# One layer norm for two, and query products ahead of the low part, in a four-layer attention and expert kernel

## The chip, the cores and the metric

The kernel runs on one core of one Trainium2 chip. The metric is the time of one execution on the device in microseconds (us), as the median of several runs. A core has a matrix engine (TensorE, PE in the profile), a vector engine (VectorE, DVE), a scalar engine (ScalarE, ACT), a general engine (GpSimd, POOL) and SyncE (SP), which here only issues DMAs. Each works through its own instructions in order; they wait for one another on semaphores.

## The reference, cut to what matters

Four layers act on `x` (2 batches x 256 tokens x 128 channels, float32), each with a cross attention to `ctx_1024` (2 x 512 x 128) and a block of experts. Both take a layer norm of `x`, and both are added to `x` with a gate. The fourth attention normalises its input once more, with the same epsilon of 1e-5, and with a scale and a shift per channel:

```python
def _layernorm(x, axis=-1, eps=1e-05):
    m = jnp.mean(x, axis=axis, keepdims=True)
    v = jnp.var(x, axis=axis, keepdims=True)
    return (x - m) / jnp.sqrt(v + eps)
...
    xn = _layernorm(x, ln_gamma, ln_beta)          # inside the fourth attention
    q = (xn @ w_q).reshape(B, SQ, NUM_HEADS, DIM_HEAD)
    scores = jnp.einsum('bqhd,bkhd->bhqk', q * SCALE, k)
...
x = x + jnp.tanh(g_xattn[3]) * _L3_xattn_ref(_layernorm(x, axis=-1), ctx_1024, ...)
```

If v is the variance of a row of `x`, the first norm leaves a row with mean 0 and variance v / (v + eps). The second norm then divides by the root of v / (v + eps) + eps. The product of both is (x - m) / sqrt(v (1 + eps) + eps^2).

## The kernel before, in words

All tensors fit on chip; tokens stand as 4 tiles of 128 partitions, and as 128 channels x 512 tokens once transposed. Matrix products are taken in float16 with each operand split into a high and a low half (`xh`, `xl`; `WH`, `WL`): W x is the sum of WH xh, WL xh and WH xl. Scores add two products: the high part of the queries (`TQ`) times the stacked high and low keys (`LK`), and the low part of the queries (`LQ`) times the same.

The first, second and fourth layer (a = 0, 1, 3 in the code) are wide: 16 heads of 64, worked through in 8 pairs of heads by a loop of which `pair` is the body. The third (a = 2, `narrow_attention`) has heads of 8. Each layer starts in the same way, by hand-written order and semaphores:

- VectorE takes the moments of `x` (L1437 statistics, L1439 aggregation, L1441 variance plus epsilon). GpSimd raises the result to -1/2 (`rsqrt`, L437). VectorE subtracts and multiplies (`standardise`, L1447, four instructions, one per tile).
- TensorE transposes the four tiles (`transpose_tokens`, L574). Before and behind them it runs matmuls whose result nobody reads (`keep_warm`, L566).
- ScalarE copies the transposed tokens to `xh` (L1207) and, in the first and fourth layer, to `xnT` in float32 (L1211; in the fourth both copies apply scale and shift). VectorE subtracts: `xl` (`tokens_lo`, L1471).
- TensorE waits for `xl` and then takes the query products of the first two heads (`first_queries`, L601): three products for each head, each as a pair of matmuls for the two halves of a bank. In the third layer this is `narrow_project(2)` (L579), three matmuls into one bank.
- ScalarE copies the high part of the queries (`first_queries_hi`, L1242; third layer `narrow_hi`, L1287), VectorE the low part (`first_queries_lo`, L1500), both for two heads one after the other.
- TensorE takes the first scores (L628 with `TQ`, L629 with `LQ`); `scores` waits for `LQ` ahead of both. VectorE takes the row maxima (`maxima`, L1510 or L1507), ScalarE the exponentials, and the loop over pairs begins.

The keys of the first pair are made beside this: ScalarE writes their high part, VectorE their low part (`keys_lo`, L1483 or L1480, for batch 0 and batch 1). In the second layer VectorE does batch 1 behind `tokens_lo`; in the fourth it does it inside the second norm, which runs on `xn` itself, with its own moments, its own `rsqrt` on GpSimd and its own `standardise`. In the fourth layer GpSimd goes on from its last `rsqrt` to `split_third_shared` (L384 and L386, four instructions that split weights of the later expert block), and from there to the loop.

Of the kernel before, what the change touches and what calls it, by code (L numbers as in the profile page):

```python
# [27 lines left out]
NT = B * QT  # L28
# [30 lines left out]
def flamingo_layers(nc, io, out):  # L59
    ctx = ExitStack()  # L60
    with ctx:
# [156 lines left out]
        def PT_of(b, hh):  # L218
# [14 lines left out]
        d_f = [sem(f"d_f{f}") for f in range(LAYERS)]  # L233
        names = """s_const s_hi0 s_ctxh s_ctxl s_split s_split0 s_tg s_x s_mv s_rs s_mv2 s_rs2 s_xn s_xn2 s_xt s_xc s_xh s_xl
            s_k s_kh s_kl s_q s_tq s_q0 s_lq s_qd s_v s_ve s_S s_max s_exp s_rc s_pn s_T s_tea s_ted s_PV s_ot s_op s_yb
# [130 lines left out]
        def _(pool):  # L366
# [138 lines left out]
            for a in range(LAYERS):  # L505
                rsqrt(s["s_mv"], s["s_rs"], LNS[2 * a] + 1)
                if a == 0:

                    split_first(2)
                if a == 3:  # L510
                    rsqrt(s["s_mv2"], s["s_rs2"], 1)
                if a == 0:
# [49 lines left out]
        def _(pe):  # L562
# [32 lines left out]
            def first_queries(a):  # L595

                for hh in range(2):
                    h, l = (W[:, Q_OFF + hh * HD:Q_OFF + (hh + 1) * HD] for W in (WH, WL))
                    for k, (lhsT, rhs) in enumerate(((h, xh), (l, xh), (h, xl))):
                        for half in range(2):  # L600
                            mm = pe.matmul(bank[T_BANK[hh]][half * HD:(half + 1) * HD, :], lhsT, rhs[:], start=k == 0,  # L601
                                           stop=k == 2, skip_group_check=True)
                    mm.then_inc(s["s_q" if hh else "s_q0"], 1)

# [8 lines left out]
            def scores(a, i, u):  # L613

                b, hh, qt = unit(u)
                par = i % 2
                n = WIDE[a] * PAIRS + i
                if u in (0, 4):
                    pe.wait_ge(s["s_kl"], n * 4 + 2 * (b + 1))
                if u in (0, 2) and isinstance(i, int) and i == 0:  # L620
                    pe.wait_ge(s["s_lq"], n * 2 + hh + 1)
                elif u in (0, 2):
                    pe.wait_ge(s["s_qd"], copied(a, i) + 2 * hh + 2)
                if not (isinstance(i, int) and i == 0 and u < 2):
                    pe.wait_ge(s["s_exp"], units(a, i) + (u - 1))
                q = par * (2 * NTOK) + (hh * NTOK + b * SQ + qt * P)
                k = LK[:, bass.ds(par * (2 * B * SK) + (hh * B * SK + b * SK), SK)]
                pe.matmul(bank[S_BANK[u % 2]][:], TQ[:, bass.ds(q, P)], k, start=True, stop=False)  # L628
                pe.matmul(bank[S_BANK[u % 2]][:], LQ[:, bass.ds(q, P)], k, start=False, stop=True).then_inc(s["s_S"], 1)  # L629

# [80 lines left out]
            def narrow_project(r):  # L711

                off = NW_Q if r == 2 else NW_K
                h, l = (W[:, off:off + C] for W in (NWH, NWL))
                ch, cl = (xh[:], xl[:]) if r == 2 else (c[:, r * SK:(r + 1) * SK] for c in (ctxH, ctxL))
                project(bank[(6, 5, 1)[r]][:], [(h, ch), (l, ch), (h, cl)], s["n_p"])

# [147 lines left out]
            def narrow_attention():  # L865
# [13 lines left out]
                pe.wait_ge(s["n_lo"], 2)  # L879
                keep_warm(5, 5)  # L880
                pe.wait_ge(s["s_xl"], NARROW + 1)
                narrow_project(2)
                keep_warm(5, 6)
# [37 lines left out]
            def attention(a):  # L921
# [12 lines left out]
                if a > 0:  # L934
                    transpose_tokens(s["s_xn2"] if a == 3 else s["s_xn"], 0 if a == 3 else NT * 2 * a, 1, 22 if a == 3 else 6)
                    keep_warm(1, 8 if a == 3 else 4)
                pe.wait_ge(s["s_xl"], a + 1)
                first_queries(a)
# [482 lines left out]
        def _(dve):  # L1421
# [12 lines left out]

            def moments(src, s_done):
                for t in range(NT):
                    (note if t < NT - 1 else link)(dve.bn_stats(stats[:, t, :], src(t)))  # L1437
                for t in range(NT):
                    note(dve.bn_aggr(mv[:, t, :], stats[:, t, :]))  # L1439
                dve.wait_ge(s["s_dve"], chain[0])  # L1440
                dve.tensor_scalar(veps[:], mv[:, :, 1], EPS, None, ALU.add).then_inc(s_done, 1)  # L1441

# [16 lines left out]
            def layernorm(n, between=None):  # L1459
                moments(lambda t: x[:, t, :], s["s_mv"])  # L1460
                if between is not None:
                    between()
                standardise(lambda t: xn[:, t, :], lambda t: x[:, t, :], s["s_rs"], LNS[n] + 1, s["s_xn"])
# [169 lines left out]
            def attention(a):  # L1633
# [8 lines left out]
                else:  # L1642
                    layernorm(2 * a, lambda: keys_lo(a, 0, 0))
                if a == 3:
                    dve.wait_ge(s["s_xn"], NT * 7)
                    moments(lambda t: xn[:, t, :], s["s_mv2"])
                    keys_lo(a, 0, 1)
                    standardise(lambda t: xn[:, t, :], lambda t: xn[:, t, :], s["s_rs2"], 1, s["s_xn2"])
                if a > 0:
                    tokens_lo(a)  # L1650
                    if a < 3:
                        keys_lo(a, 0, 1)
                    first_queries_lo(a)
# [319 lines left out]
```

## Time and profile before

| what | value |
|---|---|
| time, median of 3 runs | 669.76 us (669.12 to 670.28) |
| the profiled execution: its time, and its span from first to last instruction | 673.06 us, 670.30 us |
| busy over the span: PE, PEld, DVE, ACT, POOL | 613.3 (91%), 384.3 (57%), 489.0 (73%), 412.7 (62%), 306.5 (46%) us |
| mean granted clock of TensorE | 0.982 |

PEld is TensorE's weight load, which overlaps its matmuls. Matmuls are pipelined, so the busy time of PE counts the tails of matmuls that overlap the next, and 91% is not a share of its peak. The granted clock is in parts of full speed: 1.00 is 2.4 GHz, 0.50 is 1.2 GHz. Times within the span are counted from its first instruction.

### The profile page before, as it was taken

What the parts mean: (1) busy time and instruction counts of PE and PEld (TensorE: products, weight loads), DVE (VectorE), ACT (ScalarE), POOL (GpSimd) and SP (SyncE); (2) the same over time, 40 slices, a digit from 0 to 9 for tenths busy, and PEclk for the clock granted to TensorE, in tenths of its full rate; (3) what the DMA queues carried; (4) which work ended last, traced back from release to release, by engine and by line L of the source; (5) the groups of instructions that cost most, each with busy time, mean ns of one, the idle gap of its engine ahead of it and who ended that gap; (6) DMA issues with size and microseconds to landing.
All of it is one profiled execution on the core that took longest, in us unless ns stands there. A gap on an engine that the chain in (4) does not pass through costs nothing.

```text
span 670.3 us, 15108 instructions
## 1 busy us (share of the span) xinstructions
PE 613.3 (91%) x4692; PEld 384.3 (57%) x4692; DVE 489.0 (73%) x1185; ACT 412.7 (62%) x875; POOL 306.5 (46%) x551
## 2 busy tenths in 40 slices
PE   6799999989897999999889988889897999999887
PEld 2466666654493566666644923445463666666545
DVE  4689989846817888888559678952576888888453
ACT  4788877840226878878438037853526887778452
POOL 2466666641003666666449142210343666556343
PEclk9899999999999999999999998976999999999999
DMA  5580000000006000000000400000000000000000
GB/s 160 196 371 0 0 0 0 0 1 1 0 2 218 1 0 0 0 0 0 2 1 4 159 0 1 2 1 1 1 1 1 1 0 0 0 0 0 1 1 16
DMA packets 8061, 19.20 MB, mean 29 GB/s; under 512 B 2516, under 2 KB 4824, under 8 KB 7384
## 3 DMA queue, kind: packets, MB, share of 16 engines
q1 hardware_dynamic: 8024, 18.71, 7.7%
q8 instruction: 23, 0.38, 0.2%
q14 instruction: 14, 0.11, 0.1%
HBM read 18.44 MB, written 0.26 MB: 28 GB/s over the span
## 4 chain that ended last, share of the span: by engine, by line
PE 68%; DVE 16%; issue 7%; POOL 4%; ACT 3%; DMA 1%; SPq 1%; POOLq 0%; DVEq 0%
PE bank L637 13%; PE bank L657 12%; PE bank L579 11%; PE bank L628 6%; PE bank L629 5%; PE bank L665 3%; PE bank L1153 3%; PE bank L1123 2%; DVE nmax L1580 2%; POOL prob L443 2%; DVE wk L1730 2%; PE bank L782 2%; DVE m L1729 2%; PE bank L743 1%; DVE LK L1483 1%
## 5 line engine op out<-in xcount | busy, mean ns | idle before, releaser
L443 POOL TENSOR_SCALAR prob<-prob,prec 128x512 f32<-128x512 f32 x192 | 133.0, 695 | 131.3 <-DVE prec L1515 126.1
L1247 ACT ACTIVATE prob<-bank,nmax 128x512 f32<-128x512 f32 x192 | 132.1, 688 | 31.0 <-DVE nmax L1510 18.3
L637 PE MATMUL bank<-ident,prob 128*128 128x128 f32 x768 | 120.8, 280 | 11.7 <-POOL prob L443 11.6
L637 PEld LDWEIGHTS bank<-ident,prob 128*128 128x128 f32 x768 | 84.8, 141 | 51.7 <-issue 24.8
L1510 DVE TENSOR_REDUCE nmax<-bank 128x1 f32<-128x512 f32 x128 | 87.3, 683 | 16.3 <-PE bank L629 14.3
L657 PE MATMUL bank<-PT,V 128*64 128x256 f32 x768 | 94.1, 386 | 2.7 <-ACT V L1228 2.7
L1520 DVE COPY PT<-bank 128x512 f32<-128x512 f32 x96 | 66.0, 688 | 31.9 <-PE bank L637 30.2
L628 PE MATMUL bank<-LK,TQ 128*128 (+1 forms) x192 | 72.9, 380 | 4.9 <-ACT prob L1247 2.5
L657 PEld LDWEIGHTS bank<-PT,V 128*64 128x64 f32 x768 | 50.9, 136 | 41.9 <-issue 21.4
L629 PE MATMUL bank<-LK,LQ 128*128 (+1 forms) x192 | 73.0, 380 | 0.0
L437 POOL TENSOR_TENSOR rstd<-veps,neghalf 128x4 f32<-128x4 f32 x10 | 10.2, 1016 | 120.6 <-DVE veps L1441 120.6
L1228 ACT ACTIVATE V<-bank 128x512 f32<-128x512 f32 x48 | 28.7, 597 | 56.3 <-PE bank L579 56.2
L566 PE MATMUL bank<-ones 128*128 128x512 f16 x240 | 60.6, 395 | 1.8 <-POOL g L373 1.5
L1254 ACT ACTIVATE PT<-bank 128x512 f32<-128x512 f32 x96 | 56.9, 593 | 3.2 <-PE bank L637 2.6
L1507 DVE TENSOR_SCALAR_CACHE_REDUCE mscr<-bank 128x512 bf16<-128x512 f32 x64 | 43.6, 683 | 8.5 <-PE bank L629 7.7
L1224 ACT ACTIVATE LK<-bank 64x512 f32 (+1 forms) x64 | 37.6, 588 | 15.8 <-PE bank L579 15.0
L1483 DVE TENSOR_TENSOR LK<-bank,LK 64x512 f32 (+1 forms) x64 | 44.1, 689 | 2.0
L1580 DVE TENSOR_REDUCE nmax<-bank 128x1 f32<-128x512 f32 x64 | 40.9, 684 | 5.0 <-PE bank L743 5.0
L566 PEld LDWEIGHTS bank<-ones 128*128 128x128 f16 x240 | 23.7, 103 | 28.7 <-issue 5.6
L579 PEld LDWEIGHTS bank<-WHL,ctxH 128*128 128x128 f16 x384 | 31.3, 98 | 12.4 <-DVE LK L1483 1.6
L1247 ACT ACTIVATION_READ_ACCUMULATOR prob<-bank,nmax 128x1 f32 x192 | 38.3, 200 | 0.0
L579 PE MATMUL bank<-WHL,ctxH 128*128 (+1 forms) x384 | 37.3, 219 | 1.0 <-DVE LK L1483 0.6
(317 smaller groups left out, 1199.1 us busy)
## 6 DMA issues: line engine op xcount, KB each, us to landing
w<-in_w SPq DMA_DIRECT2D x2, 2048.0 KB, 14.1
wst<-in_wv SPq DMA_DIRECT2D x3, 512.0 KB, 6.3
wst<-in_wq SPq DMA_DIRECT2D x3, 512.0 KB, 3.6
wo<-in_wo SPq DMA_DIRECT2D x2, 512.0 KB, 10.3
wst<-in_wk SPq DMA_DIRECT2D x2, 512.0 KB, 4.8
wg<-in_wg SPq DMA_DIRECT2D x1, 1024.0 KB, 18.9
wu<-in_wu SPq DMA_DIRECT2D x1, 1024.0 KB, 20.8
wd<-in_wd SPq DMA_DIRECT2D x1, 1024.0 KB, 22.8
```

The source lines that it names most:

```text
L443: pool.tensor_scalar(prob[:, u % 4, :], prob[:, u % 4, :], prec[:, u:u + 1], 1.0, ALU.mult, ALU.mult).then_inc(s["s_pn"], 1)
L566: pe.matmul(bank[k], warm[:, 0:P], warm, start=True, stop=True)
L579: mm = pe.matmul(dst, lhsT, rhs, start=k == 0, stop=k == len(parts) - 1)
L628: pe.matmul(bank[S_BANK[u % 2]][:], TQ[:, bass.ds(q, P)], k, start=True, stop=False)
L629: pe.matmul(bank[S_BANK[u % 2]][:], LQ[:, bass.ds(q, P)], k, start=False, stop=True).then_inc(s["s_S"], 1)
L637: mm = pe.transpose(bank[T_BANK[u % 2]][:, kt * P:(kt + 1) * P], prob[:, u % 4, kt * P:(kt + 1) * P], ident[:])
L657: mm = pe.matmul(bank[PV_BANK][hh * HD:(hh + 1) * HD, 0:SQ], V[:, v:v + HD], PT[b][:, hh, kt, :], start=kt == 0, stop=kt == KT - 1, skip_g ...
L1247: act.activation(prob[:, u % 4, :], bank[S_BANK[u % 2]][:], ACT.Exp, bias=nmax[:, u:u + 1], scale=SCALES[a] if BIASED[a] else 1.0, accum_o ...
L1254: act.activation(PT[b][:, hh, :, qt * P:(qt + 1) * P], bank[T_BANK[u % 2]][:].rearrange("p (k q) -> p k q", k=KT), ACT.Copy).then_inc(s["s ...
L1510: ins = dve.tensor_reduce(nmax[:, u:u + 1], bank[S_BANK[u % 2]][:], AX.X, ALU.max, negate=True)
L1520: dve.tensor_copy(PT[b][:, hh, :, qt * P:(qt + 1) * P], bank[T_BANK[u % 2]][:].rearrange("p (k q) -> p k q", k=KT)).then_inc(s["s_ted"], 1)
L1580: dve.tensor_reduce(nmax[:, u % 16:u % 16 + 1], bank[NS_BANK[u % 3]], AX.X, ALU.max, negate=True).then_inc(s["n_max"], 1)
```

## The change

In the fourth layer the second norm goes: its moments, its power on GpSimd and its `standardise`. The epsilon of the first becomes v (1 + eps) + eps^2 there. `keys_lo` for batch 1 stands behind `tokens_lo`, as in the second layer. TensorE's warming matmuls there become 6 and 2 instead of 22 and 8; in the second layer 6 and 2 instead of 6 and 4.

In all layers the query products with `xh` wait only for `xh` and go ahead of the wait for `xl`; the products with `xl` follow. In the third layer three of the five warming matmuls stay, two ahead of the high products and one behind. The first score of a layer (u = 0) takes its product with `TQ` when `TQ` is there, and waits for `LQ` only ahead of the second product.

```diff
@@ rsqrt on GpSimd @@
-                if a == 3:
-                    rsqrt(s["s_mv2"], s["s_rs2"], 1)
@@ first_queries @@
+                def product(hh, k):
+                    W, tokens = ((WH, xh), (WL, xh), (WH, xl))[k]
+                    for half in range(2):
+                        mm = pe.matmul(bank[T_BANK[hh]][half * HD:(half + 1) * HD, :],
+                                       W[:, Q_OFF + hh * HD:Q_OFF + (hh + 1) * HD], tokens[:], start=k == 0, stop=k == 2,
+                                       skip_group_check=True)
+                    return mm
+
+                pe.wait_ge(s["s_xh"], a + 1)
                 for hh in range(2):
-                    h, l = (W[:, Q_OFF + hh * HD:Q_OFF + (hh + 1) * HD] for W in (WH, WL))
-                    for k, (lhsT, rhs) in enumerate(((h, xh), (l, xh), (h, xl))):
-                        for half in range(2):
-                            mm = pe.matmul(bank[T_BANK[hh]][half * HD:(half + 1) * HD, :], lhsT, rhs[:], start=k == 0,
-                                           stop=k == 2, skip_group_check=True)
-                    mm.then_inc(s["s_q" if hh else "s_q0"], 1)
+                    for k in range(2):
+                        product(hh, k)
+                pe.wait_ge(s["s_xl"], a + 1)
+                for hh in range(2):
+                    product(hh, 2).then_inc(s["s_q" if hh else "s_q0"], 1)
@@ scores @@
-                if u in (0, 2) and isinstance(i, int) and i == 0:
+                if u == 0 and isinstance(i, int) and i == 0:
+                    pe.wait_ge(s["s_tq"], n * 2 + 1)
+                elif u == 2 and isinstance(i, int) and i == 0:
                     pe.wait_ge(s["s_lq"], n * 2 + hh + 1)
...
                 pe.matmul(bank[S_BANK[u % 2]][:], TQ[:, bass.ds(q, P)], k, start=True, stop=False)
+                if u == 0 and isinstance(i, int) and i == 0:
+                    pe.wait_ge(s["s_lq"], n * 2 + 1)
                 pe.matmul(bank[S_BANK[u % 2]][:], LQ[:, bass.ds(q, P)], k, start=False, stop=True).then_inc(s["s_S"], 1)
@@ narrow_attention @@
-                keep_warm(5, 5)
+                keep_warm(5, 2)
+                pe.wait_ge(s["s_xh"], NARROW + 1)
+                h, l = (W[:, NW_Q:NW_Q + C] for W in (NWH, NWL))
+                pe.matmul(bank[1][:], h, xh[:], start=True, stop=False)
+                pe.matmul(bank[1][:], l, xh[:], start=False, stop=False)
+                keep_warm(5, 1)
                 pe.wait_ge(s["s_xl"], NARROW + 1)
-                narrow_project(2)
+                pe.matmul(bank[1][:], h, xl[:], start=False, stop=True).then_inc(s["n_p"], 1)
@@ attention, TensorE @@
-                    transpose_tokens(s["s_xn2"] if a == 3 else s["s_xn"], 0 if a == 3 else NT * 2 * a, 1, 22 if a == 3 else 6)
-                    keep_warm(1, 8 if a == 3 else 4)
-                pe.wait_ge(s["s_xl"], a + 1)
+                    transpose_tokens(s["s_xn"], NT * 2 * a, 1, 6)
+                    keep_warm(1, 2)
                 first_queries(a)
@@ moments @@
-                dve.tensor_scalar(veps[:], mv[:, :, 1], EPS, None, ALU.add).then_inc(s_done, 1)
+                if twice:
+                    dve.tensor_scalar(veps[:], mv[:, :, 1], 1.0 + EPS, EPS * EPS, ALU.mult, ALU.add).then_inc(s_done, 1)
+                else:
+                    dve.tensor_scalar(veps[:], mv[:, :, 1], EPS, None, ALU.add).then_inc(s_done, 1)
@@ layernorm @@
-                moments(lambda t: x[:, t, :], s["s_mv"])
+                moments(lambda t: x[:, t, :], s["s_mv"], n == 6)
@@ attention, VectorE @@
-                if a == 3:
-                    dve.wait_ge(s["s_xn"], NT * 7)
-                    moments(lambda t: xn[:, t, :], s["s_mv2"])
-                    keys_lo(a, 0, 1)
-                    standardise(lambda t: xn[:, t, :], lambda t: xn[:, t, :], s["s_rs2"], 1, s["s_xn2"])
                 if a > 0:
                     tokens_lo(a)
-                    if a < 3:
-                        keys_lo(a, 0, 1)
+                    keys_lo(a, 0, 1)
                     first_queries_lo(a)
```

## Rows read from the trace of the kernel before

**Rows 1.** The page, part 4: the chain that ended last, shares by engine.

```profile
PE 68%; DVE 16%; issue 7%; POOL 4%; ACT 3%; DMA 1%; SPq 1%; POOLq 0%; DVEq 0%
```

**Rows 2.** The chain in order of time, fourth layer's start: start, length (us), what.

```profile
497.45 1.13 DVE xn L1447 x4
...
503.43 0.78 ACT xh L1207
...
504.98 0.70 DVE xl L1471
...
505.73 0.86 PE bank L601 x6
...
506.61 0.61 ACT TQ L1242
...
508.70 0.70 DVE nmax L1510
```

**Rows 3.** Timeline, the same start: start, length, engine, line, operation, count, idle before.

```profile
496.05 1.02 POOL L437 TENSOR_TENSOR rstd<-veps,neghalf 128x4 f32<-128x4 f32 x1 [5.59 <-DVE veps L1441]
...
500.17 1.01 POOL L437 TENSOR_TENSOR rstd<-veps,neghalf 128x4 f32<-128x4 f32 x1 [3.10 <-DVE veps L1441]
501.13 0.29 POOL L384 CAST wu<-wsin 128x128 f16<-128x128 f32 x1
...
501.56 1.45 DVE L1447 TENSOR_SCALAR xn<-xn,mv,rstd 128x128 f32<-128x128 f32 x4
...
502.24 0.43 POOL L386 TENSOR_TENSOR wu<-vsin,wu 128x128 f16<-128x128 f32 x1
...
507.24 1.34 DVE L1500 SCALAR_TENSOR_TENSOR LQ<-bank,TQ 128x512 f16<-128x512 f32 x2 [1.56 <-ACT TQ L1242]
```

**Rows 4.** Timeline of VectorE, second layer's start.

```profile
206.58 0.69 DVE L1471 TENSOR_TENSOR xl<-bank,xh 128x512 f16<-128x512 f32 x1 [1.05 <-ACT xh L1207]
...
207.30 1.41 DVE L1483 TENSOR_TENSOR LK<-bank,LK 64x512 f16<-64x512 f32 x2
...
208.84 1.34 DVE L1500 SCALAR_TENSOR_TENSOR LQ<-bank,TQ 128x512 f16<-128x512 f32 x2
...
210.30 1.29 DVE L1510 TENSOR_REDUCE nmax<-bank 128x1 f32<-128x512 f32 x2
```

**Rows 5.** Timeline, third layer's start.

```profile
388.58 2.24 DVE L1447 TENSOR_SCALAR xn<-x,mv,rstd 128x128 f32<-128x128 f32 x4 [0.48 <-POOL rstd L437]
...
391.54 1.25 PE L566 MATMUL bank<-ones 128*128 128x512 f16 x5 [0.33 <-DVE hS L1564]
...
392.06 0.68 DVE L1471 TENSOR_TENSOR xl<-bank,xh 128x512 f16<-128x512 f32 x1
...
393.66 0.69 ACT L1287 ACTIVATE hT<-bank,qb 128x512 f16<-128x512 f32 x1 [1.82 <-PE bank L579]
```

**Rows 6.** Timeline of VectorE, first layer's start.

```profile
15.12 1.41 DVE L1500 SCALAR_TENSOR_TENSOR LQ<-bank,qb,TQ 128x512 f16<-128x512 f32 x2
...
16.64 0.69 DVE L1507 TENSOR_SCALAR_CACHE_REDUCE mscr<-bank 128x512 bf16<-128x512 f32 x1
```

**Rows 7.** Stretches: length, busy (count) of five engines, granted clock, DMA share.

```profile
24.00:27.00 3.00, 3.00 (x13) 1.64 (x12) 1.20 (x4) 2.10 (x4) 1.30 (x2) 0.64 0.67 213
...
453.00:463.00 10.00, 9.85 (x107) 6.44 (x108) 0.35 (x2) 3.32 (x8) 0.00 (x0) 0.50 0.01 2
202.00:212.00 10.00, 7.30 (x41) 3.14 (x40) 8.22 (x21) 5.79 (x11) 1.01 (x1) 1.00 0.96 349
```

**Rows 8.** Timeline of TensorE, first pair of the first and fourth layer.

```profile
22.23 0.63 PE L637 MATMUL bank<-ident,prob 128*128 128x128 f32 x4 [2.59 <-POOL prob L443]
...
26.54 0.38 PE L628 MATMUL bank<-LK,TQ 128*128 128x512 f16 x1
...
511.34 0.66 PE L637 MATMUL bank<-ident,prob 128*128 128x128 f32 x4 [0.39 <-POOL prob L443]
...
514.00 0.38 PE L628 MATMUL bank<-LK,TQ 128*128 128x512 f16 x1
```
## What is expected of the change, and why

> **What bounds the kernel now.** I read the page first, for its chain of work that ended last: TensorE has 68% of it, VectorE 16%, ScalarE 3% [rows 1]. The 40 slices of the page show TensorE near full in the attention loops, so a change outside those loops pays only where a layer starts and the engines hand one token block from one to the next. Next I read the same chain in order of time through the start of each layer. At the fourth it runs without a break through VectorE, TensorE and ScalarE, each instruction released by the one before: standardise, copy of the high part, low part, query products, query copies, scores, first maximum [rows 2]. What is taken out there comes off the end, as long as nothing beside it is late next. So third came the timelines of the four starts, for what runs beside the chain [rows 3 to 6], and last the granted clock, since the change also takes away matmuls that only keep TensorE busy [rows 7, 8].
>
> **The fourth layer, norms.** The first standardise starts at 497.45 [rows 2], the second at 501.56 [rows 3]: 4.11 us for four statistics, four aggregations, the epsilon, one `keys_lo`, the power on GpSimd and again four standardise instructions. The change drops all of that but `keys_lo`, which goes behind the low part. The one standardise still starts at 497.45. Its length is the first choice. Alone it took 1.13 [rows 2]; the second took 1.45, and beside it GpSimd ran the four instructions of `split_third_shared` (the first at 501.13, the last until 502.67) [rows 3]. Those follow the power at once in GpSimd's order. Today the first power starts at 496.05 and the standardise 1.40 later, the second at 500.17 and the standardise 1.39 later [rows 2, 3]. So after the change GpSimd's four instructions will stand beside the only standardise, at the same offset. I take 1.45, which makes the shift of everything behind it exactly 4.11. The ends for the range are 1.13 (0.32 more gain) and 2.24, what the same four instructions took in the third layer beside GpSimd's longer split [rows 5] (0.79 less).
>
> The Trainium skill (SBUF — State Buffer, "Who interferes with whom") says that VectorE, in some modes, and GpSimd take a common port pair in turn as an exclusive lock, and the loser waits for the whole instruction. The rows agree that the two slow each other, but not that a whole instruction is lost each time: 0.32 us over four. What a full block would cost is a rival below.
>
> The epsilon now has two operations. The trace has no such instruction of this size; one with two operations and 32 times as many elements takes 1.13 / 4 = 0.28 [rows 2]. So it costs between nothing and 0.28 more; I take nothing, the nearest being the same instruction on the same four columns.
>
> **The fourth layer, queries.** With the shift of 4.11, the copy `xh` runs from 499.32 to 500.10 and `xl` from 500.87 to 501.57 [rows 2]. TensorE now begins at `xh`. Three pairs of products took 0.86, a single product takes 0.38 [rows 2, 8], so a further pair costs at most (0.86 - 0.38) / 2 = 0.24, and the four high pairs are issued by 500.10 + 0.05 + 0.96 = 501.11 (0.05 is TensorE's start behind `xl` today), ahead of `xl`. Behind `xl` stands one pair for the first head: 501.57 + 0.05 + 0.38 + 0.03 = 502.03. ScalarE's copy (0.61) ends at 502.64, where the shift alone would give 506.61 - 4.11 + 0.61 = 503.11.
>
> Now something else is late. VectorE runs `keys_lo` (1.41 in the second layer [rows 4]) behind `xl`: 501.60 to 503.01. The low query part can start at 503.04, not 502.66. Today it starts at 507.24: 4.20 earlier. The two low parts take 1.34 [rows 3], to 504.38. Today the maximum starts 1.46 behind the first low part, with both halves of the score between; with the first half done ahead, that is one product of 0.22 less, and the score is there at 503.04 + 1.24 = 504.28. The first maximum stands behind the second low part in VectorE's order, which is a little later, so it starts at 504.41 against 508.70: **4.29 us**, of which 0.18 is from the reordering.
>
> **The second layer.** `keys_lo` runs on VectorE from 207.30 to 208.71, and the low query part starts at 208.84 [rows 4], waiting for ScalarE. With the high products ahead (`xh` is there by 206.58, where `xl` starts), four pairs end by 207.59, the low pair by 207.97, the copy by 208.60: before VectorE is free. So VectorE sets the start, 208.74. The first maximum then stands behind the low parts, 208.74 + 1.34 + 0.03 = 210.11 against 210.30: **0.19**. TensorE gains some 0.3 that VectorE doesn't take.
>
> **The third layer.** Five warming matmuls fill 391.54 to 392.79, 0.25 each, as long as `xl` takes to come (392.06 + 0.68) [rows 5]. After the change two of the five places hold the high products and the fifth is as before, so the low product starts where the first of three starts today, 392.74 + 0.05, and needs 0.38. ScalarE's `hT` follows 0.03 behind, at 393.20 instead of 393.66: **0.45**. VectorE is free by then, and GpSimd ends its split before the step that follows.
>
> **The first layer.** ScalarE and VectorE set this start, not the products. Only the first half of the score leaves the path, and the maximum then waits for the low parts: 15.12 + 1.41 + 0.03 = 16.56 against 16.64 [rows 6]: **0.08**.
>
> **Nothing for the rest.** No DMA moves, and the loads that these starts wait for have landed. The added waits (for `xh`, and for the query copy ahead of the low copy) are met before, or together with, a wait that stood there; behind them on TensorE stand the products and scores that waited there already. Each could cost 0.05, the gap from `xl` to the products. The warming matmuls taken away (22 to 6 and 8 to 2 here, 4 to 2 in the second layer) are hidden behind other engines' work; they cost something only if the clock falls.
>
> **Sum:** 4.29 + 0.19 + 0.45 + 0.08 = 5.01. The profiled execution took 673.06 (span 670.30, 2.76 around it) and would take 668.05. It lies 3.30 (0.5%) above the median of the runs, 669.76; the same microseconds come off that: **664.75**. Bounds of the terms: 4.11 - 0.79 - 0.28 = 3.04 with nothing from the reordering, the slow standardise and the dear epsilon, up to (4.29 + 0.32) + 0.41 + 0.45 + 0.22 = 5.69 with the fast standardise and, in the two first layers, a VectorE that is late nowhere (0.19 + 0.22 and 0.22). That is 664.1 to 666.7. Runs of the kernel before lie some 0.6 to either side of their median, and the three bad ends won't come together, so 663.5 to 666.4 is the forecast's own range.
>
> **Rivals.**
> *The clock falls once at a start.* In the first layer TensorE waited 2.59 us before its transposes [rows 8], and the granted clock was 0.64 in the stretch 24 to 27 [rows 7], most of it at 1.2 GHz. From those transposes to the product at 26.54 it took 4.31; the same steps in the fourth layer at full clock took 514.00 - 511.34 = 2.66 [rows 8]. So a fall costs 1.65. For it: fewer warming matmuls. Against it: the second layer's start, with 6 + 4 of them, kept 1.00 throughout [rows 7], and the longest wait worked out above for the fourth, from the query copy to its low part, is some 1.2 us. It gives 666.4. The Trainium skill (TensorE: Matmul & The Clock Gate, "What's actually happening") speaks for this rival: activity releases the throttle, and idling brings it back. The rows of the first layer agree with that.
> *The lock blocks in full.* If each standardise waited out one of GpSimd's instructions (two of 0.29 and two of 0.43 [rows 3]), they would take 1.13 + 1.44 = 2.57, 1.12 more: 665.9. Against it: the same pairing took 1.45.
> *The reordering brings nothing*, because TensorE doesn't reach the high products before `xl`: only 4.11 remains, 665.65. For it, ScalarE and VectorE eat most of it in three layers; against it, the third layer, where nothing else is near.
> *One low-clock stretch less* in the third layer, whose tail has the clock at 0.50 for 10 us [rows 7] and whose timing shifts by 0.7: 663.1.
> *Not faster.* The clock falls at the fourth start and stays at 1.2 GHz into the loop, where TensorE is the bound. At 1.65 a stretch like that of the first layer, three in a row cost 4.95 and end the gain; four make it slower, 671.3. For it: the third layer's 10 us at 0.50 [rows 7]. Against it: in the first layer the clock was back as soon as the products ran densely.
>
> **Chances.** Forecast 0.68; one fall 0.10; full block 0.05; reordering nothing 0.10; one stretch less 0.03; clock stays low 0.04, half of it within 0.2%, half slower. 0.2% (1.3 us) is about what runs of this kernel can tell from no change. So faster 0.96, same 0.02, slower 0.02. The range takes in the bounds, the block and one fall: 663.4 to 666.5; outside lie the clock that stays low, the stretch less and the tails.
>
> **What the profile after should show.** Four fewer statistics from `xn` and one power less; the one standardise at about 1.45, with GpSimd's split beside it; `xh` 4.1 earlier against the `x` update; high products ahead of `xl`; the low query part right behind `keys_lo`; the maximum 0.03 behind the second low part; in the third layer one product between `xl` and `hT`; clock 1.00 at all starts but the first. Wrong would be a standardise near 1.1 or 2.6, a clock below 1.00 in the 15 us behind the fourth layer's keys, or a loop that starts earlier and ends no earlier.

## The result, and the profile after

The changed kernel takes 665.65 us, the median of 20 runs (661.37 to 671.39); the kernel before took 670.04 beside it (20 runs, 661.52 to 673.45). The ratio is 0.995 [0.9927, 0.9973]: 4.4 us by the medians, 3.4 by the ratio, 1.8 to 4.9 by its interval. So it is faster, but by less than the 5.0 forecast, and the runs of each kernel scatter over 10 to 12 us.

The chain of work that ended last has the same shares as before [rows 1]. Timeline of the fourth layer's start after the change (start, length, engine, line, operation, count, idle before and who ended it):

```profile
490.81 0.75 DVE L1697 SCALAR_TENSOR_TENSOR x<-bank,tg,x 128x512 f32<-128x512 f32 x1 [1.25 <-PE bank L1166]
...
493.17 1.01 POOL L437 TENSOR_TENSOR rstd<-veps,neghalf 128x4 f32<-128x4 f32 x1 [5.59 <-DVE veps L1455]
494.14 0.29 POOL L384 CAST wu<-wsin 128x128 f16<-128x128 f32 x1
...
494.56 1.45 DVE L1463 TENSOR_SCALAR xn<-x,mv,rstd 128x128 f32<-128x128 f32 x4
...
496.43 0.78 ACT L1220 ACTIVATE xh<-bank,ln 128x512 f16<-128x512 f32 x1 [1.02 <-PE bank L572]
...
497.26 1.05 PE L598 MATMUL bank<-xh,WHL 128*64 128x512 f16 x8 [0.44 <-ACT xh L1220]
...
498.70 1.41 DVE L1499 TENSOR_TENSOR LK<-bank,LK 64x512 f16<-64x512 f32 x2
...
498.73 0.62 PE L598 MATMUL bank<-xl,WHL 128*64 128x512 f16 x4 [0.41 <-DVE xl L1487]
...
499.18 1.08 ACT L1255 ACTIVATE TQ<-bank 128x512 f16<-128x512 f32 x2 [1.30 <-PE bank L598]
...
499.92 0.38 PE L636 MATMUL bank<-LK,TQ 128*128 128x512 f16 x1
500.14 1.29 DVE L1516 SCALAR_TENSOR_TENSOR LQ<-bank,TQ 128x512 f16<-128x512 f32 x2
...
500.89 0.39 PE L639 MATMUL bank<-LK,LQ 128*128 128x512 f16 x1 [0.60 <-DVE LQ L1516]
...
501.35 1.28 DVE L1526 TENSOR_REDUCE nmax<-bank 128x1 f32<-128x512 f32 x2
```

One power on GpSimd, one standardise of 1.45 beside GpSimd's split, the high products ahead of `xl`, the low query part right behind `keys_lo`: the steps stand as forecast. From the update of `x` to the first maximum it is 501.35 - 490.81 = 10.54. Before, the update stood here, and the maximum at 508.70 [rows 2]:

```profile
493.69 0.75 DVE L1687 SCALAR_TENSOR_TENSOR x<-bank,tg,x 128x512 f32<-128x512 f32 x1 [1.25 <-PE bank L1153]
```

That is 15.01. The start gives 4.47.

The first score is now divided: its first half runs at 499.92, and TensorE then waits 0.60 for `LQ`. That gap comes back below.

Timeline of VectorE, second layer's start after the change:

```profile
207.43 0.69 DVE L1487 TENSOR_TENSOR xl<-bank,xh 128x512 f16<-128x512 f32 x1 [1.05 <-ACT xh L1220]
...
209.59 1.29 DVE L1516 SCALAR_TENSOR_TENSOR LQ<-bank,TQ 128x512 f16<-128x512 f32 x2
...
210.79 1.28 DVE L1526 TENSOR_REDUCE nmax<-bank 128x1 f32<-128x512 f32 x2
```

Behind `xl` the maximum comes after 3.36 instead of 3.72 [rows 4]: 0.36. Third layer's start after the change:

```profile
391.08 0.38 PE L892 MATMUL bank<-xh,TQ 128*128 128x512 f16 x1
391.16 0.67 DVE L1487 TENSOR_TENSOR xl<-bank,xh 128x512 f16<-128x512 f32 x1
...
391.89 0.39 PE L896 MATMUL bank<-xl,TQ 128*128 128x512 f16 x1
...
392.32 0.69 ACT L1300 ACTIVATE hT<-bank,qb 128x512 f16<-128x512 f32 x1 [1.39 <-PE bank L896]
```

`hT` starts 1.16 behind the start of `xl` instead of 1.60 [rows 5]: 0.44. In the first layer the maximum follows the start of `LQ` by 1.33 instead of 1.52 [rows 6]: 0.19. These distances repeat in all four profiles of the changed kernel and in both of the kernel before, though the start of that `LQ` itself scatters by up to 1 us.

So the starts bring 4.47 + 0.36 + 0.44 + 0.19 = 5.46. Where the rest goes is seen from several profiles, each cut at the same events (us; "loop" is the attention from the first maximum to the update of `x`; `look2` is a second profile of the kernel before, and `again`, `look3`, `look4` are further profiles of the changed kernel, all below):

```
                         before  look2 |  after  again  look3  look4
first layer, to x        140.20 140.09 | 140.51 140.19 141.27 139.41
second layer's loop      128.51 128.50 | 128.35 128.49 128.48 129.75
second layer's experts    46.37  49.21 |  45.13  46.37  46.37  46.34
third layer, from hT      73.66  73.65 |  72.12  72.27  69.14  71.87
third layer's experts     26.37  27.85 |  26.37  26.38  26.37  26.39
fourth layer's start      15.01  15.01 |  10.54  10.55  10.55  10.54
fourth layer's loop      128.52 128.52 | 128.50 129.69 129.64 130.21
fourth layer's experts    29.60  29.60 |  29.23  29.23  29.23  29.23
```

The starts repeat to 0.01. Several stages whose work the change leaves alone scatter by 1 to 5 us, in both kernels. But one stage behind the change moved in one direction: the fourth loop is longer in three of four profiles, by 1.14 to 1.71. (The second layer's loop is longer in one of the four; that comes back at the end of the experiments.) Stretches of these profiles (length, busy time and count of TensorE, weight loads, VectorE, ScalarE, GpSimd, granted clock, DMA): the fourth start, and the 7 us behind its first maximum. First the profile with the result, then `again`:

```profile
490.81:501.35 10.54, 8.39 (x44) 3.46 (x42) 8.27 (x22) 6.38 (x10) 2.35 (x5) 1.00 0.00 0
501.35:508.35 7.00, 5.07 (x28) 2.63 (x26) 4.64 (x12) 4.93 (x12) 2.90 (x6) 1.00 0.00 0
```

```profile
490.54:501.09 10.55, 8.39 (x44) 3.46 (x42) 8.29 (x22) 6.39 (x10) 2.36 (x5) 1.00 0.00 0
501.09:508.09 7.00, 5.72 (x24) 2.87 (x23) 3.65 (x9) 4.33 (x11) 2.77 (x5) 0.76 0.00 0
```

The starts are equal; behind them the granted clock is 0.76 in the second, a mixture of its two levels, 1.00 and 0.50. Such a stretch at 0.50 is called a fall here. The timeline of TensorE in `again` shows, inside the fall, score products at 0.63 and the transposes at 1.12:

```profile
503.11 0.63 PE L639 MATMUL bank<-LK,LQ 128*128 128x512 f16 x1
503.71 1.12 PE L647 MATMUL bank<-ident,prob 128*128 128x128 f32 x4
504.62 0.63 PE L636 MATMUL bank<-LK,TQ 128*128 128x512 f16 x1
```

At 2.4 GHz the same product took 0.38 and the transposes 0.66 [rows 8].

### The profile page after: what moved, and what is told of

Its sections match the earlier page's. It is cut to its first block, busy times and chain, and to the rows that moved or that the text cites. A ratio compares the mean times of both kernels' runs of the same rounds, so it can differ in the third digit from the quotient of the medians.

```text
span 662.6 us, 15042 instructions
## 1 busy us (share of the span) xinstructions
PE 608.0 (92%) x4666; PEld 381.8 (58%) x4666; DVE 484.8 (73%) x1172; ACT 412.0 (62%) x875; POOL 304.3 (46%) x550
## 4 chain that ended last, share of the span: by engine, by line
PE 68%; DVE 16%; issue 7%; POOL 4%; ACT 3%; DMA 1%; SPq 1%; POOLq 0%; DVEq 0%
PE bank L647 13%; PE bank L667 13%; PE bank L577 10%; PE bank L636 5%; PE bank L639 5%; PE bank L675 3%; PE bank L1166 3%; PE bank L1136 2%; DVE nmax L1596 2%; POOL prob L443 2%; DVE wk L1740 2%; PE bank L791 2%; DVE m L1739 2%; DVE LK L1499 1%; PE bank L752 1%
## 5 line engine op out<-in xcount | busy, mean ns | idle before, releaser
L564 PE MATMUL bank<-ones 128*128 128x512 f16 x214 | 55.6, 400 | 1.8 <-POOL g L373 1.5
L564 PEld LDWEIGHTS bank<-ones 128*128 128x128 f16 x214 | 21.5, 105 | 25.9 <-issue 6.3
```

The lines of the kernel that those rows point to most:

```text
L564: pe.matmul(bank[k], warm[:, 0:P], warm, start=True, stop=True)
```

## Experiments

Two theories were put to the chip. Theory one: the starts give what they show and the rest is scatter of the clock. Theory two: the changed fourth start lets the clock fall behind it (the first rival), and pays back a part. For each run stand its median time and its ratio to the kernel before on the same chip, with the interval; "loop" is that of the fourth layer, from the run's one profile.

**The parts alone.** `norm_only` is the kernel before with the fused norm; `products_only` is the changed kernel with the second norm and its 22 warming matmuls put back; `after_again` is the changed kernel.

```diff
# norm_only, against the kernel before
-                    transpose_tokens(s["s_xn2"] if a == 3 else s["s_xn"], ..., 1, 22 if a == 3 else 6)
-                    keep_warm(1, 8 if a == 3 else 4)
+                    transpose_tokens(s["s_xn"], NT * 2 * a, 1, 6)
+                    keep_warm(1, 4)
...
# products_only, against the changed kernel
+                    moments(lambda t: xn[:, t, :], s["s_mv2"])
+                    standardise(lambda t: xn[:, t, :], lambda t: xn[:, t, :], s["s_rs2"], 1, s["s_xn2"])
```

> The kernel before with the fused norm alone (fourth layer warms with 6 and 4 matmuls, keys_lo of batch 1 behind the low part); all products and scores wait as before. From the x update ahead of the fourth layer to its first maximum: before 15.01, after 10.54. First theory (the starts gave what they show, the rest of the run only scatters with TensorE's clock): 10.9, the other three starts as before (maximum at 16.64; 9.89; 8.48 from x update to hT), and a time 4.1 us under before, ratio 0.994. Second theory (the sparser warming lets the clock fall more often and pays back 1 to 2 us): the same spans at the starts or a clock below 1.00 in one of them, and a time only 2 to 3 us under before, 0.996.

> The kernel after with the second norm put back (22 warming matmuls ahead of its transposes, 2 behind): products with the high part ahead, first score's first half ahead. First theory: the first three starts as after (16.43; 9.53; 8.05), the fourth 14.3 to 14.4 instead of 15.01, since keys_lo is out of the way there; 1.6 us under before, ratio 0.9975. Second theory: here only the second layer's 4 to 2 and the fourth's 8 to 2 warming matmuls are missing, so nearly the same as the first.

> The changed kernel once more, for its spans at the four starts and for more runs. First theory: starts as in its first profile to 0.05 (16.43; 9.53; 8.05; 10.54), so 5.5 us less than before at the starts together, and a time 4 to 6 us under before; where the time of a run is high its mean granted clock is low. Second theory: starts the same, the time 2.5 to 4 us under before, and a lower mean clock than the kernel before.

Measured: `norm_only` 668.71 us, 0.9943 [0.9912, 0.9974]; `products_only` 671.66, 0.9987 [0.9954, 1.002]; `after_again` 666.09, 0.9927 [0.9888, 0.9966]; the kernel before 670.88. The fourth start of `norm_only`:

```profile
496.90 0.75 DVE L1682 SCALAR_TENSOR_TENSOR x<-bank,tg,x 128x512 f32<-128x512 f32 x1 [1.25 <-PE bank L1151]
...
507.80 1.29 DVE L1511 TENSOR_REDUCE nmax<-bank 128x1 f32<-128x512 f32 x2
```

and of `products_only`:

```profile
491.92 0.75 DVE L1705 SCALAR_TENSOR_TENSOR x<-bank,tg,x 128x512 f32<-128x512 f32 x1 [1.25 <-PE bank L1168]
...
506.24 1.28 DVE L1528 TENSOR_REDUCE nmax<-bank 128x1 f32<-128x512 f32 x2
```

10.90 and 14.32: the norms give 4.11 as forecast, the reordering another 0.36 behind the fused norm and 0.69 behind the two. In the whole, the fused norm's gain is seen, the reordering's alone is not. The fourth loop was 128.60 and 128.51, no fall; `after_again` had it. The mean granted clock of `after_again` is lower than that of the kernel before beside it (0.978 against 0.984), as theory two expected, but those of the two parts, whose profiles show no fall there, are 0.979 as well, so it doesn't decide.

**More warming, in and outside the changed start.** `after_warm4` adds warming matmuls to the fourth start; `after_hold` and `before_hold` add them where the profiles showed low clock elsewhere; `after_hold_warm4` has both.

```diff
# in the fourth start (warm4)
+                if a == 3:
+                    keep_warm(4, 2)
                 pe.wait_ge(s["s_xl"], a + 1)
...
+                    if a == 3:
+                        keep_warm(4, 3)
                     pe.wait_ge(s["s_lq"], n * 2 + 1)
...
+                    if a == 3 and u == 2:
+                        keep_warm(4, 5)
                     scores(a, 0, u)
# elsewhere (hold)
+                    if a == 0 and first and u == 0:
+                        keep_warm(T_BANK[0], 10)
...
-                    if j < 2:
+                    if j < 2 or j >= 11:
```

> The changed kernel with more warming matmuls in the fourth layer's start alone, where TensorE waits: 8 instead of 6 ahead of the transposes, 2 ahead of the wait for xl, 3 between the two halves of the first score, 5 ahead of the third score. Theory one (the starts give what they show, about 5.3 us in all, and the rest is scatter of TensorE's clock that the change neither makes nor cures): no gain over the changed kernel, about 4.5 us under the kernel before, ratio near 0.993; the fourth start stays at 10.54 us from the update of x to the first maximum and the attention behind it at 128.5 us. Theory two (the changed fourth start leaves TensorE idle often enough that the clock sometimes falls there, as it did at 502.5 us in the second of two profiles of the changed kernel, with 129.69 us instead of 128.50 us for the attention behind it): the fall goes away, the attention is 128.5 us in the profile, and the mean time falls by 0.5 to 1 us under that of the changed kernel; mean granted clock up by 0.001 to 0.003.

> The changed kernel with warming matmuls added where the profiles show the clock at 0.50 in stages that the change does not touch: 10 ahead of the first layer's first transposes of probabilities, 4 instead of 2 and 43 instead of 41 in the first routing, 2 ahead of the wait for the narrow queries also for the later groups of the fourth layer, and 2 more in two places at the end of the narrow attention. The kernel before gets the same additions in a run beside it. Both theories expect fewer low stretches and a higher mean clock than the 0.979 of the changed kernel. Theory one: the two kernels with the additions lie 5.0 to 5.6 us apart, the sum of the starts. Theory two: less than 4.5 us apart, as the fall at the changed fourth start is left in.

> The kernel before with the same warming matmuls added in stages that the change does not touch. Both theories: not slower than the kernel before, ratio 0.996 to 1.000, with fewer low stretches. It is the partner of the changed kernel with these additions: theory one expects 5.0 to 5.6 us between them, theory two under 4.5 us.

> The changed kernel with both sets of added warming matmuls, those of the fourth start and those of the stages that the change does not touch. Theory one: the same time as with the second set alone, within 0.3 us. Theory two: 0.5 to 1 us under it, since the fall at the fourth start goes away. By either it is the fastest or level with the fastest, 660 to 664 us, ratio to the kernel before 0.985 to 0.992.

Measured: `after_warm4` 666.24, 0.9908 [0.9869, 0.9947]; `after_hold` 663.84, 0.9906 [0.9864, 0.9948]; `before_hold` 668.80, 0.9959 [0.9932, 0.9985]; `after_hold_warm4` 664.69, 0.9899 [0.9857, 0.9942]. The fourth loop was 128.46 and 128.44 with the start warmed, 129.86 in `after_hold`, 128.42 in `before_hold`: where falls happen goes by theory two. The whole doesn't decide. `after_hold` lies 4.96 under `before_hold` by the medians, 3.5 (standard error 1.0) by the means. The gain of 0.5 to 1 us that theory two expected from warming the start isn't seen: `after_warm4` is level with the changed kernel, and `after_hold_warm4` lies 0.85 over `after_hold` by the medians and 0.4 under it by the means (standard error 1.2). The profiles of both warmed kernels show falls in the third and the fourth layer's experts (27.85, and 31.91 or 31.90). The first of these lies ahead of the warmed start, and the second profile of the kernel before has it too, so it can't be a fall that the warming moved.

**Those warmed too, and more profiles.**

```diff
# after_hold_all, against after_hold_warm4
-                transpose_tokens(s["s_xn"], NT * (2 * f + 1), 6, 15)
+                transpose_tokens(s["s_xn"], NT * (2 * f + 1), 6, 18 if f == 3 else 16)
...
-                    keep_warm(6, 1)
+                    keep_warm(6, 3 if f > 1 else 1)
...
+                    if f == 2 and c == 2:
+                        keep_warm(6, 5)
```

> The changed kernel with both sets of added warming matmuls and a third set, in the two stages where the profiles of both runs with the warmed fourth start showed the clock at 0.50 (third and fourth layer's experts, 26.37 to 27.85 us and 29.23 to 31.90 us): 1 and 3 more ahead of the transposes there, 2 more behind them, 5 ahead of the third chunk of the third layer's hidden products. If the clock falls where TensorE has been left idle, those two stages go back to 26.4 and 29.2 us, the mean granted clock is 0.992 or more, and the times lie under those with the first two sets by 1 to 3 us, 660 to 663 us. If the places of the falls do not follow the idle, only the two stages move, other falls come, and the time stays at 664 to 665 us. Theory one (starts as shown, the rest scatter) is for no change in the starts: 9.53, 8.05 and 10.54 us.

> The changed kernel unaltered, a third profile. Of three profiles so far with the changed fourth start and no warming added to it, two (the second of the changed kernel, and the one with warming added elsewhere) show the clock fall at 500 to 506 us, with 129.7 to 129.9 us for the attention behind it instead of 128.5. Theory two expects that fall again in about half of the profiles; theory one, scatter that is no more frequent there than elsewhere, expects it in no more than one of the next two. The starts themselves: 9.53, 8.05 and 10.54 us by both.

> The changed kernel unaltered, a fourth profile; as for the third: theory two expects the fall at the fourth start in about half of the profiles, theory one in no more than one of these two. The starts by both 9.53, 8.05 and 10.54 us.

> The kernel before unaltered, a second profile. Both theories: starts as in the first, 9.89, 8.48 and 15.01 us, and no fall of the clock at the fourth start (attention behind it 128.5 us), since four profiles with its reordering or its norm left out or in showed none there. Low stretches elsewhere, in other places than in the first profile. If the fall comes at the old fourth start too, the changed start is not what brings it.

Measured: `after_hold_all` 661.52 (six runs, 660.34 to 662.00), 0.9832 [0.9805, 0.986]; loop 128.51; experts 26.37 and 29.24 as expected. Both further profiles of the changed kernel (664.35 and 666.50) show the fall, that of the kernel before (675.75) doesn't. Theory one had allowed the fall in one of the two.

**The fall by itself.** With the other stages warmed: `after_hold_rest` is `after_hold_all` without the warming in the fourth start; `before_hold_all` and `norm_hold_all` are the kernel before and the fused norm alone with that same warming; `after_hold_all2` repeats `after_hold_all`.

> The changed kernel with all three sets of added warming matmuls again, as the partner of the three runs beside it. Both theories: 661 to 662 us as before, attention behind the fourth start 128.5 us.

> The changed kernel with the added warming everywhere but in its fourth start. Theory two (the fall of the clock at the changed fourth start is what the change pays back): the profile shows the clock at 0.50 near 500 us and 129.7 to 130.2 us for the attention behind it, and the runs lie 1.0 to 1.7 us over the partner with that start warmed too, 662.5 to 663.3 us. Theory one (scatter): within 0.4 us of the partner, and the attention at 128.5 us.

> The kernel before with the same added warming in the stages that the change does not touch. Theory two: no fall at the old fourth start, so it lies over the partner by the sum of the starts, 5.2 to 5.6 us (4.46 + 0.43 + 0.36, and up to 0.3 of the first layer): 666.6 to 667.2 us; and over the changed kernel with its fourth start left unwarmed by only 3.6 to 4.4 us, which is what the change gave in the first measurement. Theory one: 5.2 to 5.6 us over both.

> The fused norm alone, without the reordering of the products, with the added warming in the stages that the change does not touch. Its fourth start takes 10.90 us against 15.01 before and has shown no fall of the clock in its one profile. Theory one: 4.1 us under the kernel before with the same warming, 662.5 to 663.2 us. Theory two leaves open whether the fall belongs to the norm or to the reordering: the same 4.1 us if it belongs to the reordering, and 2.4 to 3.0 us, with 129.7 us or more for the attention behind the start, if it belongs to the norm.

Measured: `after_hold_all2` 662.69, 0.9872 [0.9824, 0.992]; `after_hold_rest` 665.25, 0.9892 [0.9847, 0.9937]; `before_hold_all` 668.40, 0.9969 [0.9936, 1.0001]; `norm_hold_all` 662.19, 0.9866 [0.9819, 0.9912]. The 7 us behind the first maximum of `after_hold_rest`, then of `after_hold_all2`:

```profile
502.34:509.34 7.00, 5.73 (x24) 2.88 (x23) 3.66 (x9) 4.33 (x11) 2.77 (x5) 0.76 0.00 0
```

```profile
497.46:504.46 7.00, 6.15 (x33) 3.10 (x31) 4.64 (x12) 4.93 (x12) 2.90 (x6) 1.00 0.01 2
```

Loops of 129.57 and 128.42. `before_hold_all` lies 5.7 over the warmed one (theory two expected 5.2 to 5.6) and 3.2 over the unwarmed one (3.6 to 4.4), each with a standard error near 1. The order is that of theory two, but the times alone are some two standard errors from theory one, and the unwarmed kernel lies 2.6 over the warmed one where 1.0 to 1.7 was expected (its profile has a low stretch in the third layer too, 73.47 against 68.65). The profiles carry the case. The fused norm alone shows no fall (128.48), so the fall belongs to the reordering, or to the two warming matmuls that the start lost with it, which the next group puts back. Its time is level with the whole change warmed: it lies 6.2 under `before_hold_all` where 4.1 was expected, and the 1.4 us that the reordering gives in the starts isn't seen in the whole.

**Which part of the reordering.** Each kernel is `after_hold_rest` with one thing put back or filled in the fourth start.

```diff
# rest_6_and_4
+                    keep_warm(1, 4 if a == 3 else 2)
# rest_score_late
+                    if a == 3:
+                        pe.wait_ge(s["s_lq"], n * 2 + 1)
+                    else:
+                        pe.wait_ge(s["s_tq"], n * 2 + 1)
# rest_warm_xl
+                if a == 3:
+                    keep_warm(4, 2)
                 pe.wait_ge(s["s_xl"], a + 1)
```

> The changed kernel with warming added everywhere but in its fourth start, and there 4 instead of 2 warming matmuls behind the transposes, as the fused norm alone has. If these two matmuls are what is missing, the clock stays at 1.00 behind the start and the attention takes 128.5 us; if the order of the products or of the first score brings the fall, 0.76 in the 7 us behind the first maximum and 129.6 to 130.2 us remain. They may hold up the query products by up to 0.44 us, as they stand ahead of them.

> The same kernel with the first score of the fourth layer again waiting for both of its operands, so that its two halves run together as in the kernel before. The start becomes up to 0.15 us longer (10.54 to 10.7 us). If the divided score brings the fall, the attention behind it goes to 128.5 us; if not, 129.6 to 130.2 us remain.

> The same kernel with two warming matmuls between the query products on the high part and the wait for the low part, where TensorE waits 0.41 us, and nothing else added to the fourth start. If that gap brings the fall, the attention behind the start goes to 128.5 us and the start stays at 10.54 us; if not, 129.6 to 130.2 us remain.

Measured: `rest_6_and_4` 663.67, 0.9893 [0.9829, 0.9957], loop 130.17; `rest_score_late` 660.85, 0.9879 [0.9805, 0.9953], loop 128.47; `rest_warm_xl` 665.29, 0.9901 [0.9863, 0.9939], loop 129.70. The times don't tell the three apart. Start and stretch behind it of `rest_score_late`, then of `rest_6_and_4`:

```profile
486.06:496.86 10.80, 8.18 (x43) 3.47 (x42) 8.36 (x21) 6.38 (x10) 2.34 (x5) 1.00 0.00 0
496.86:503.86 7.00, 5.11 (x28) 2.62 (x26) 4.64 (x11) 4.91 (x12) 2.88 (x6) 1.00 0.00 0
```

```profile
488.35:498.89 10.54, 8.81 (x46) 3.65 (x44) 8.28 (x21) 6.39 (x10) 2.35 (x5) 1.00 0.00 0
498.89:505.89 7.00, 5.33 (x21) 2.78 (x20) 3.46 (x9) 4.43 (x11) 2.77 (x5) 0.76 0.00 0
```

The two warming matmuls put back don't keep the clock (130.17), and those in the 0.41 gap don't either (129.70). Only the whole first score does, at a start 0.26 longer (at most 0.15 was expected), and it does so with TensorE less busy (8.18 of 10.80) than in the start that loses it (8.81 of 10.54).

Over all profiles, the fall behind the fourth start came so often:

| fourth start | profiles with the fall |
|---|---|
| fused norm, divided first score, gaps not all warmed | 7 of 8 |
| the same, warmed throughout | 0 of 4 |
| first score whole, with either norm | 0 of 7 |
| divided first score behind two norms | 0 of 1 |

That the reordering brings the fall, and warming the gaps keeps it away, rests on these counts. That within the reordering it is the division of the score, and not the order of the query products, rests on the one profile of `rest_score_late`; as one in eight of the falling kind shows no fall either, this is likely and not shown. Whether the fall needs the fused norm beside the division (one profile without), and why busy time over the start doesn't order the cases, stays open.

The second layer's start got a divided score too, with two warming matmuls fewer. Behind it the clock fell in 3 of the 14 profiles with that start (`look4`, `after_warm4` and `rest_6_and_4`; loops of 129.75, 129.93 and 130.13 instead of 128.3 to 128.5) and in none of the six with the old one. The 7 us behind its first maximum in `look4`:

```profile
208.57:215.57 7.00, 5.40 (x22) 2.75 (x21) 3.66 (x9) 4.39 (x11) 3.38 (x7) 0.76 0.26 95
```

So few cases don't show that the change brings it there. No run took that start apart.

## Why the prediction was wrong, point by point

**The fourth layer's norms** came out to the hundredth: 4.11, with the standardise at 1.45 beside GpSimd's split. The epsilon cost nothing (0.17 before and after).

**The reordering in the starts** was under-sized in three of four layers: 0.36, 0.36 and 0.19 measured in the fourth, second and first against 0.18, 0.19 and 0.08. The mis-sized term is the same in each: the maximum was put 0.03 behind the end of the two low parts, 1.37 behind their start (1.44 in the first layer); it came 1.21, 1.20 and 1.33 behind, in the fourth layer 0.08 ahead of the end that the profile gives them. The third layer's 0.44 was forecast as 0.45. So the starts gave 5.46 for 5.01.

**The clock is the step that failed.** It was forecast at 1.00 in all starts but the first, with a fall at a start as the first rival at 0.10. Behind the fourth start it fell in three of four profiles of the changed kernel. The argument against the rival rested on the second layer's old start, which kept 1.00 [rows 7], and on a longest wait of 1.2 us; but the part that matters, the divided score, was in no row of before. Its price was put at 1.65 from the first layer [rows 8]; measured 1.19, 1.14 and 1.71. With it (three profiles in four, 1.35 each on the mean) the account is 5.46 + 0.37 (below) - 0.75 x 1.35 = 4.8, and 4.5 with one fall in four of 1.25 behind the second start. The medians give 4.4, the ratio 3.4, so 1.1 may be left over, within its interval. The Trainium skill (TensorE: Matmul & The Clock Gate, "What's actually happening") says that activity releases the throttle and idling brings it back. The fourth starts warmed throughout agree, as four of four kept 1.00 behind them, but total busy time in the start did not order the rest.

**The scatter** was also mis-sized: 0.6 to either side, from three runs of before; 20 runs reached from 661.52 to 673.45. A shift by a constant from one profiled run, with a range of 3 us, promised too much. That 665.65 lies in the range 663.5 to 666.4 is in part luck: 0.45 more in the starts and 0.37 in the last stage came against some 1.0 lost to the clock, and the ratio, taken off the 669.76 that the forecast began with, gives 666.4, the upper end.

**The other rivals.** The full lock didn't come in the standardise (1.45). "The reordering brings nothing" gave 665.65, the very median, for another reason than the true one: the traces show TensorE at the high products ahead of `xl`, and 1.35 gained in the starts, of which the clock took back about 1.0 on the mean of four profiles. The third layer's last low stretch (442 to 463 us before) came in both profiles of the kernel before and in two of the changed kernel's four, shorter in a third (`again`) and not at all in `look3`. With so few, nothing says that the change makes it rarer.

**Not forecast at all:** the last experts take 29.23 in every profile with the fused norm and 29.60 in every one with two, apart from falls of 2.67 on top of either. Timelines of VectorE there, before and then after:

```profile
662.66 1.44 DVE L1854 TENSOR_TENSOR PT<-PT,bank 128x512 f32<-128x512 f32 x2 [0.79 <-PE bank L1137]
```

```profile
654.91 0.69 DVE L1864 TENSOR_TENSOR PT<-PT,bank 128x512 f32<-128x512 f32 x1 [0.42 <-PE bank L1150]
```

One product starts 0.37 later with the old norm. The matmul that it waits for isn't late: in both profiles it starts 0.62 behind the start of VectorE's product before. The cause wasn't tried.

## What to carry to other kernels

Time taken off a start is read to the hundredth from the chain, but what the clock does behind a new order of TensorE's work isn't in the old trace: give a fall the weight of an open question, and price it. Here dividing a short run of products to begin early won 0.26 us, and the falls behind it cost 1.1 to 1.7. Warming matmuls in the gaps kept both the short start and the clock in four profiles (10.54 or 10.55, loops of 128.42 to 128.51); leaving the first score whole kept the clock in its one profile, for 0.26.

The versions with warming everywhere or with the score left whole, `after_hold_all` (661.52 and 662.69) and `rest_score_late` (660.85), are the fastest here with the whole reordering, each 9 to 11 us under the kernel before beside it, though `norm_hold_all` (662.19) is level with them. Where all parts ran together, 5.7 of the 8.7 us are the change with its start warmed, and 3.0 the warming in other stages.

## What the runs showed of the hardware

The clock falls at different places in different profiles of one kernel, and warming matmuls hold it up: its mean is 0.979 in the runs of the changed kernel, 0.993 and 0.996 in the two sets of `after_hold_all`.

VectorE's instruction `mk` runs twice, 0.28 in the first layer's routing and longer in the second's. There it takes one of three lengths: the changed kernel, the kernel before and its second profile (count, then shortest, middle and longest in ns):

```profile
L1741 DVE TENSOR_SCALAR mk<-wk x2: 280/542/804, 174.1 to 364.0; 16x256 f32<-16x256 f32 x2
```

```profile
L1731 DVE TENSOR_SCALAR mk<-wk x2: 282/1174/2067, 173.2 to 363.7; 16x256 f32<-16x256 f32 x2
```

```profile
L1731 DVE TENSOR_SCALAR mk<-wk x2: 282/1783/3284, 172.3 to 362.8; 16x256 f32<-16x256 f32 x2
```

That is 0.80, 2.07 and 3.28 us, steps of 1.27 and 1.21, while GpSimd runs `hS` products of 1.26 beside it. The Trainium skill (SBUF — State Buffer, "Who interferes with whom") has the loser of the shared port pair wait for the whole instruction of the other. Here the steps agree with that, while the four standardise instructions beside GpSimd's split lost 0.32 together. The stage's length follows `mk`: 45.13, 46.37 and, with a fall as well, 49.21.
